# Output scatters that wait for the preceding tile only where the expert differs, and a tile's low first-layer weights subtracted by VectorE alone

## The edit

The semaphore that counts landed scatters becomes two, one for even and one for odd slots. A slot's scatters now always wait for those of two slots before; for those of the slot directly before they wait only where that slot has another expert (or either is a spare one). VectorE works out the count to wait for with the slot table, and GpSimd reads it from there for each slot. Two slots of one expert never hold the same row of the output. The second edit takes the low first-layer weights from GpSimd altogether: VectorE subtracts all 1024 columns in one instruction, and GpSimd's routing scatters of the last two groups are no longer interleaved with that work.

```diff
@@ -113,6 +113,7 @@
         slot_e = sb("slot_e", [P, SLOT_TILES], F32)
         slot_ei = sb("slot_ei", [P, SLOT_TILES], I32)
         slot_row = sb("slot_row", [P, SLOT_TILES], I32)
+        sent_before = sb("sent_before", [P, SLOT_TILES], I32)
...
@@ -233,6 +234,7 @@
         cmp_a = view(at_cmp, SLOT_TILES * E).rearrange("p (s e) -> p s e", e=E)
         cmp_b = view(at_cmp + SLOT_TILES * E, SLOT_TILES * E).rearrange("p (s e) -> p s e", e=E)
         slot_f = view(at_cmp + 2 * SLOT_TILES * E, SLOT_TILES)
+        same_e = view(at_cmp + 2 * SLOT_TILES * E + SLOT_TILES, SLOT_TILES)
...
@@ -246,6 +248,7 @@
         sent = [sem(f"s_sent{r}") for r in range(RINGS)]
         stage_w2 = [sem(f"s_stage_w2_{b}") for b in range(2)]
         xg_in = [sem(f"s_xg_in{r}") for r in range(2)]
+        y_sent = [sem(f"s_y_sent{r}") for r in range(2)]
...
@@ -500,48 +504,36 @@
 
 
 
-            def send_y(s, q, n):
+            def send_y(s, q, n, pair):
+
                 pool.wait_ge(S["y_ready"], 2 * s + 2)
-                if later(s, 1):
-                    pool.wait_ge(S["y_sent"], 32 * s)
+                if later(s, 2):
+                    pool.wait_ge(y_sent[q % 2], 32 * pair)
+                if later(s, 3):
+                    before = pool.value_load(sent_before[0:1, bass.ds(s, 1)], min_val=32, max_val=16 * SLOT_TILES)
+                    pool.wait_ge(y_sent[1 - q % 2], before)
+                elif s:
+                    pool.wait_ge(y_sent[1 - q % 2], 32)
                 carry_waits(n)
                 for h in range(2):
                     pool.indirect_dma_start(out=out[:, :], out_offset=bass.IndirectOffsetOnAxis(y_row[:, q, h:h + 1], 0),
                                             in_=ybuf[:, q % 2, h, :], in_offset=None,
-                                            compute_op=ALU.add).then_inc(S["y_sent"], 16)
-
-            def low_weights(s, b, n):
-
-                pool.wait_ge(S["wcur_high"], s + 1)
-                carry_waits(n)
-                e = pool.value_load(slot_ei[0:1, bass.ds(s, 1)], min_val=0, max_val=E - 1)
-                pool.tensor_tensor(w1cur[:, b, 1, H:EW], w1r[:, bass.ds(e * EW + H, H)], w1cur[:, b, 0, H:EW].bitcast(F32),
-                                   ALU.subtract).then_inc(S["wcur_low1"], 1)
-
-            pool.wait_ge(S["w1_in"], 16 * KD)
-            pool.wait_ge(S["early_table"], 1)
-
-            low_weights(0, 0, 1)
-            low_weights(1, 1, 2)
-            scatter(GROUPS - 2, 0, 4)
-            low_weights(2, 0, 3)
-            low_weights(3, 1, 4)
-            scatter(GROUPS - 2, 4, GROUP)
+                                            compute_op=ALU.add).then_inc(y_sent[q % 2], 16)
+
+            scatter(GROUPS - 2)
             for t in LAST_STORES:
                 q, count = store_of(t)
                 pool.wait_ge(x1_kept[q], count)
             pool.wait_ge(S["rows_zeroed"], 16)
             for s in range(8):
-                send_y(s, s % 4, 2 * s + 5)
-                low_weights(s + 4, s % 2, 2 * s + 6)
+                send_y(s, s % 4, s + 1, s // 2)
                 if s < GROUP:
                     scatter(GROUPS - 1, s, s + 1)
             with pool.Fori(2, SLOT_TILES // 4 - 1) as i:
                 for q in range(4):
-                    send_y(4 * i + q, q, 8 * i + 2 * q + 5)
-                    low_weights(4 * i + q + 4, q % 2, 8 * i + 2 * q + 6)
+                    send_y(4 * i + q, q, 4 * i + q + 1, 2 * i + q // 2)
             for q in range(4):
-                send_y(SLOT_TILES - 4 + q, q, 2 * SLOT_TILES - 3 + q)
+                send_y(SLOT_TILES - 4 + q, q, SLOT_TILES - 3 + q, (SLOT_TILES - 4 + q) // 2)
 
 
         @block.scalar
@@ -832,6 +824,12 @@
                 dve.tensor_reduce(slot_e[:, first:end], cmp_a[:, 0:n, :], AX_X, ALU.add)
                 then(dve.tensor_tensor(cmp_b[:, 0:n, :], cmp_a[:, 0:n, :], jump[:, :].unsqueeze(1).to_broadcast(size), ALU.mult))
                 dve.tensor_scalar(slot_ei[:, first:end], slot_e[:, first:end], float(E - 1), None, ALU.min)
+                lo = max(first, 1)
+                then(dve.tensor_scalar(sent_before[:, lo:end], slot_no[:, lo - first:n], float(first + 1), None, ALU.add))
+                then(dve.tensor_scalar(sent_before[:, lo:end], sent_before[:, lo:end], 1, 5, ALU.logical_shift_right, ALU.logical_shift_left))
+                then(dve.tensor_tensor(same_e[:, lo:end], slot_e[:, lo:end], slot_e[:, lo - 1:end - 1], ALU.is_equal))
+                then(dve.scalar_tensor_tensor(same_e[:, lo:end], slot_e[:, lo:end], float(E), same_e[:, lo:end], ALU.is_lt, ALU.mult))
+                dve.scalar_tensor_tensor(sent_before[:, lo:end], same_e[:, lo:end], -32.0, sent_before[:, lo:end], ALU.mult, ALU.add)
                 then(dve.tensor_reduce(slot_f[:, 0:n], cmp_b[:, 0:n, :], AX_X, ALU.add))
                 then(dve.scalar_tensor_tensor(slot_f[:, 0:n], slot_no[:, 0:n], float(TILE), slot_f[:, 0:n], ALU.mult, ALU.add))
                 if first:
@@ -900,8 +898,8 @@
                     dve.wait_ge(S["h_ready"], KH * (s - 1))
                 dve.tensor_copy(b1cur[:, b, :], b1t[:, bass.ds(e * KH, KH)])
                 dve.wait_ge(S["wcur_high"], s + 1)
-                dve.tensor_tensor(w1cur[:, b, 1, 0:H], w1r[:, bass.ds(e * EW, H)], w1cur[:, b, 0, 0:H].bitcast(F32),
-                                  ALU.subtract).then_inc(S["wcur_low0"], 1)
+                dve.tensor_tensor(w1cur[:, b, 1, :], w1r[:, bass.ds(e * EW, EW)], w1cur[:, b, 0, :].bitcast(F32),
+                                  ALU.subtract).then_inc(S["wcur_low"], 1)
 
             def split_x(s, b):
                 dve.wait_ge(S["xn_ready"], KD * s + KD)
@@ -923,34 +921,34 @@
                 dve.tensor_tensor(htl[:, b, m, :], hbuf[:, b, m, :], hth[:, b, m, :].bitcast(F32),
                                   ALU.subtract).then_inc(S["htl_ready"], 1)
 
-            def softmax(s, q):
+            def softmax(s, q, pair):
 
                 if later(s, 4):
-                    dve.wait_ge(S["y_sent"], 32 * (s - 3))
+                    dve.wait_ge(y_sent[q % 2], 32 * (pair - 1))
                 dve.tensor_copy(y_row[:, q, :], xg[:, q % 2, :, D])
                 dve.wait_ge(S["tanh_ready"], s + 1)
                 if later(s, 4):
                     dve.wait_ge(S["y_ready"], 2 * (s - 3))
                 dve.tensor_scalar(weight[:, q, :], half_tanh[:, q % 2, :], 0.5, 0.5, ALU.mult, ALU.add).then_inc(S["weight_ready"], 1)
 
-            def bias_y(s, q, e):
+            def bias_y(s, q, e, pair):
                 dve.wait_ge(S["y_ps"], 2 * s + 2)
                 dve.wait_ge(S["weight_ready"], s + 1)
                 if later(s, 2):
-                    dve.wait_ge(S["y_sent"], 32 * (s - 1))
+                    dve.wait_ge(y_sent[q % 2], 32 * pair)
                 b = q % 2
                 dve.tensor_tensor(ybuf[:, b, :, :], bank[6 + b][:, :].rearrange("p (h d) -> p h d", h=2),
                                   b2_bc[:, bass.ds(e * D, D)].unsqueeze(1).to_broadcast([P, 2, D]),
                                   ALU.add).then_inc(S["yb_ready"], 1)
 
-            def expert_step(s, q, next_in, experts, last=False):
+            def expert_step(s, q, next_in, experts, pairs, last=False):
 
 
                 b = q % 2
                 if later(s, 2):
                     e = experts[q - 2] if q - 2 in experts else \
                         dve.value_load(slot_ei[0:1, bass.ds(s - 2, 1)], min_val=0, max_val=E - 1)
-                    bias_y(s - 2, (q - 2) % 4, e)
+                    bias_y(s - 2, (q - 2) % 4, e, pairs + (q - 2) // 2)
                 last = last or not later(s, 1)
                 if not last:
                     e = experts[q + 1] = dve.value_load(slot_ei[0:1, bass.ds(s + 1, 1)], min_val=0, max_val=E - 1)
@@ -961,7 +959,7 @@
                     split_x(s + 1, 1 - b)
                 split_h(s, b, 1)
                 if not last:
-                    softmax(s + 1, (q + 1) % 4)
+                    softmax(s + 1, (q + 1) % 4, pairs + (q + 1) // 2)
 
             dve.wait_ge(S["w1_in"], 16 * KD)
             dve.wait_ge(S["b1_in"], 16 * KH)
@@ -969,32 +967,32 @@
             e = dve.value_load(slot_ei[0:1, 0:1], min_val=0, max_val=E - 1)
             low_weights(0, 0, e)
             leads(0, 0, 16)
-            softmax(0, 0)
+            softmax(0, 0, 0)
             split_x(0, 0)
             leads(1, 1, 16)
             e = dve.value_load(slot_ei[0:1, 1:2], min_val=0, max_val=E - 1)
             low_weights(1, 1, e)
-            softmax(1, 1)
+            softmax(1, 1, 0)
             split_x(1, 1)
             dve.wait_ge(S["b2_in"], 16)
             experts = {}
             table_counts(fill, late=True)
             table_sums(late=True)
             for q in (0, 1):
-                expert_step(q, q, 16 * ((q + 1) // 2 + 1), experts)
+                expert_step(q, q, 16 * ((q + 1) // 2 + 1), experts, 0)
             table_rows(EARLY, SLOT_TILES)
             for q in (2, 3):
```

(20 more changed lines are left out.)

## The computation

```python
def reference(x, src, dst, node_vec, ...):
    x = x + _L0_gnn_ref(_layernorm(x, axis=-1), edge_index, node_vec, ...)   # degree features -> relu(feats @ W1 + b1) @ W2 + b2
    x = x + _L0_ffn_ref(_layernorm(x, axis=-1)[None], ...)[0]
    return x

def _L0_ffn_ref(x, gamma, beta, Wr, br, W1, b1, W2, b2):
    ...
    logits = jnp.einsum('bsd,de->bse', xn, Wr) + br
    top_vals, top_idx = jax.lax.top_k(logits, K)                             # K = 2 of E = 8
    w = jax.nn.softmax(top_vals, axis=-1)
    w_full = jnp.einsum('bsk,bske->bse', w, jax.nn.one_hot(top_idx, E, dtype=w.dtype))
    y = jnp.zeros(x.shape[:-1] + (DOUT,), x.dtype)
    for e in range(E):
        h = jax.nn.gelu(jnp.einsum('bsd,dh->bsh', xn, W1[e]) + b1[e], approximate=False)
        y_e = jnp.einsum('bsh,hd->bsd', h, W2[e]) + b2[e]                    # D = 256, H = 512
        y = y + y_e * w_full[..., e, None]
    return y
```

## The kernel as it stood

| | |
|---|---|
| time, median of 3 runs | 708.0 us (709.02, 708.0, 683.87) |
| time of the profiled execution | 682.77 us |
| its span | 680.7 us, mean granted TensorE clock 0.954 |
| busy share of the span | TensorE 81%, VectorE 81%, GpSimd 66%, ScalarE 53% |
| scatters into the output (L509) | 112, 184.6 us busy, 1648 ns each |
| GpSimd's half of the low weights (L518) | 56, 102.7 us busy, 1835 ns each |

### Its profile

The page is one execution under the profiler, slowest core; times in us unless marked ns, Lnnn a source line. Parts: engine busy times, 40 slices in busy tenths (PEclk is TensorE's granted clock), DMA queues, the critical chain, the costliest instruction groups (busy, mean ns, idle before and its releaser), DMA issues. The chain is left out here.

```text
span 680.7 us, 16008 instructions
## 1 busy us (share of the span) xinstructions
PE 551.4 (81%) x4415; PEld 514.2 (76%) x4416; DVE 553.5 (81%) x1190; ACT 358.7 (53%) x791; POOL 448.0 (66%) x437
## 2 busy tenths in 40 slices
PE   4986792999997558888788988998898899799870
PEld 3976682587876557878788988998898789798860
DVE  6999994568777639887889989988998998999940
ACT  0113100375555445666575766766767667667640
POOL 2675850006777778888767777777677677777753
PEclk9999999999999558998899999999999999999995
DMA  8623003614774463655443434434445344344432
GB/s 281 164 69 123 0 1 81 211 59 169 220 232 165 135 203 114 145 136 100 75 70 62 90 64 68 87 63 80 74 67 86 64 69 86 62 72 83 69 40 31
DMA packets 58791, 69.27 MB, mean 102 GB/s; under 512 B 13074, under 2 KB 45019, under 8 KB 58636
## 3 DMA queue, kind: packets, MB, share of 16 engines
q0 software_dynamic: 21344, 27.65, 23.1%
q1 hardware_dynamic: 37420, 41.31, 20.9%
HBM read 32.05 MB, written 36.87 MB: 101 GB/s over the span
## 5 line engine op out<-in xcount | busy, mean ns | idle before, releaser
L509 POOL DMA_INDIRECT out_dram<-arena,y_row x112 | 184.6, 1648 | 34.1 <-issue 33.0
L1121 PE MATMUL bank<-xth,w1cur 128*128 128x256 f32 x448 | 135.3, 302 | 59.0 <-DVE xtl L912 46.1
L617 ACT ACTIVATE hbuf<-bank,b1cur 128x256 f32<-128x256 f32 x224 | 99.4, 470 | 136.2 <-PE bank L1123 136.2
L489 POOL DMA_INDIRECT routed<-arena,dest x98 | 98.8, 1008 | 86.7 <-DVE dest L800 58.4
L1121 PEld LDWEIGHTS bank<-xth,w1cur 128*128 128x128 f32 x448 | 88.5, 198 | 70.1 <-issue 68.3
L1137 PE MATMUL bank<-w2h,hth 128*128 x448 | 130.2, 291 | 0.8 <-DVE htl L923 0.8
L1123 PE MATMUL bank<-xth,w1cur 128*128 128x256 f32 x448 | 129.7, 290 | 0.0
L1122 PE MATMUL bank<-xtl,w1cur 128*128 128x256 f32 x448 | 129.6, 289 | 0.0
L1138 PE MATMUL bank<-w2l,hth 128*128 x448 | 125.7, 281 | 0.0
L1139 PE MATMUL bank<-w2h,htl 128*128 x448 | 125.6, 280 | 0.0
L923 DVE TENSOR_TENSOR htl<-hbuf,hth 128x512 fp32r<-128x512 f32 x112 | 111.3, 993 | 12.5 <-ACT hth L625 10.4
(11 more groups left out here) (174 smaller groups left out, 1020.5 us busy)
## 6 DMA issues: line engine op xcount, KB each, us to landing
xg<-routed SPq DMA_DIRECT2D x56, 259.0 KB, 3.2
arena<-in_x_dram SPq DMA_DIRECT2D x6, 896.0 KB, 7.0
w1r<-in_L_ffn_W_dram SPq DMA_DIRECT2D x2, 2048.0 KB, 12.8
hbuf<-in_L_ffn_W_dram SPq DMA_DIRECT2D x8, 512.0 KB, 3.8
out_dram<-arena SPq DMA_DIRECT2D x7, 512.0 KB, 3.5
routed<-pad_rows SPq DMA_DIRECT2D x9, 259.0 KB, 3.8
out_dram<-arena SPq DMA_DIRECT2D x6, 384.0 KB, 2.6
out_dram<-arena,y_row POOLq DMA_INDIRECT x112, 4.0
```

The costliest lines, as they stand in the source:

```text
L489: pool.indirect_dma_start(out=routed[:, :], out_offset=bass.IndirectOffsetOnAxis(dest[0:rows, g % RINGS, k, j:j + 1], 0), in_=ring[g % RIN ...
L509: pool.indirect_dma_start(out=out[:, :], out_offset=bass.IndirectOffsetOnAxis(y_row[:, q, h:h + 1], 0), in_=ybuf[:, q % 2, h, :], in_offse ...
L617: act.activation(hbuf[:, b, m, :], bank[2 + 2 * b + m // 2][:, (m % 2) * TILE:(m % 2 + 1) * TILE], ACT.Gelu, bias=b1cur[:, b, m:m + 1]).th ...
L1121: pe.matmul(o, w1cur[:, b, 0, cols], xth[:, b, k, :], start=(k == 0), stop=False)
```

## Timing with the edit

The edit saved 6.0% of the run time.

The changed kernel takes 642.56 us (median of 10 runs) against 684.17 us for the kernel before (median of 10, the three from ahead of the prediction among them): the ratio is 0.940 (95% interval 0.937 to 0.942), faster by 6.0%. Of either kernel a few executions take some 25 us longer than the others, at a lower granted clock, like those of 708 and 709 us before; the ratios leave these out.

A forecast was written before the change was run, and what follows sets the result against it. VectorE's chain bounds each slot, then TensorE. Terms sum to 37 us, 646 us against the profiled 682.8, or about 670 if the median falls at the slower times; forecast between, 650 us, range 637 to 675.

The forecast's parts named there:

- TensorE becomes the limit: Expert part: VectorE's chain gets about 1.1 us a slot shorter, more than the 0.75 us that TensorE waits.
- 512 more columns on VectorE cost about 0.55 us: Each slot: VectorE takes over GpSimd's half of the low weights, estimated at 0.55 us, against about 1.7 us excess removed.
- The middle brings 28 us: Middle and end of the expert part: 0.65 us saved in each of some 44 slots, 28 us.
- The waits were given no part in the middle: Middle slots: the gain was put down to VectorE's shorter chain; scatters waiting for landings, 6.4 us apart, counted only at the end.
- 7 us at the start: Start of the expert part: 7 us saved of TensorE's 12.8 us in two waits for GpSimd's half of the weights.
- 4 us at the end: End of the kernel: with no backlog the last scatter finishes some 4 us sooner, though spare slots still wait.
- 2 us for VectorE's extra work on the slot table: Slot table: the extra table work on VectorE costs about 2 us.
- The way to end slower: Whole kernel: a gapless TensorE gets the lower clock for longer, 25 us atop the high times, 725 us; slower 0.02.

## Looking back

### Why the prediction was right, and where its terms were off

**The main cause.** The kernel became 6.0% faster because GpSimd's subtraction of half the low weights no longer stops VectorE once a slot. Before, that subtraction took 1.9 us in each slot, and the VectorE instruction that stood beside it was lengthened by nearly as much: 2.37 us instead of 0.69. VectorE's chain set when TensorE could begin a slot. Such a stop stands in each of the 42 slots from 345 to 642 us, though not always at the low hidden part: that was lengthened in 16 of them, a subtraction of low weights in 4 and a small instruction over 2 or 4 columns in 22. Three of the stops in the kernel before, each VectorE's instruction and then GpSimd's:

```profile
374.61 3.06 DVE L903 TENSOR_TENSOR w1cur<-w1r,w1cur 128x512 fp32r<-128x512 f32 x1
375.22 1.90 POOL L518 TENSOR_TENSOR w1cur<-w1r,w1cur 128x512 fp32r<-128x512 f32 x1
...
504.03 2.37 DVE L923 TENSOR_TENSOR htl<-hbuf,hth 128x512 fp32r<-128x512 f32 x1 [0.51 <-ACT hth L625]
503.93 1.90 POOL L518 TENSOR_TENSOR w1cur<-w1r,w1cur 128x512 fp32r<-128x512 f32 x1
...
524.67 2.20 DVE L892 SCALAR_TENSOR_TENSOR lead<-xg,slot_e 128x2 f32<-128x2 f32 x1 [0.28 <-issue]
524.97 1.87 POOL L518 TENSOR_TENSOR w1cur<-w1r,w1cur 128x512 fp32r<-128x512 f32 x1
```

Put back as idle work that nobody reads or waits for, such a subtraction makes the changed kernel take 706.8 us instead of 642.6; three register reads of GpSimd at the same place, by an estimate about as long, leave it at 644.4 us, and a fill without input (1.66 us), which lengthens VectorE's casts and not its two-input subtractions of 512 columns, makes it 673.8 us. So neither the dependence on GpSimd's half nor the time that GpSimd spends is the cause; GpSimd's access to the on-chip memory beside VectorE's is. Together these runs show the cause; no run kept GpSimd's half and freed VectorE from it.

**TensorE becomes the limit: right.** The prediction said that VectorE's chain would get about 1.1 us shorter, more than TensorE waited. VectorE's busy time in the 50 us from 490 to 540 us comes to 6.4 us a slot before (44.82 us, slots of 7.17 us) and 5.4 after (41.81 us, slots of 6.41 us). TensorE is now busy for 49.1 us of 50 in the middle, 44.6 before, and a slot takes 6.41 us instead of 7.17 (mean of slots 15 to 48).

**512 more columns on VectorE cost about 0.55 us: right.** 0.69 us became 1.23 us.

**The middle brings 28 us: too small.** It brought 36.6 us, 0.78 us in each of 47 slots, where the sum had 0.65 us in 44. The prediction had itself read 0.75 us of waiting in each slot, and took 0.65 without giving a reason.

**The waits were given no part in the middle: this was the step that missed.** The prediction spoke of the relaxed waits only at the end of the kernel. With the weights moved alone and every slot's scatters still waiting for the last ones, the kernel took 662.3 us (0.966); with the waits relaxed alone 689.8 us (1.007); with both 642.6 us (0.940). So relaxing the waits brings nothing (it cost 0.7%) while a slot takes 7.2 us, and it brings 2.6% (6.0% - 3.4%) once the weights are moved. The reason is a closed chain of a tiny addition, two scatters and their landing: about 6.4 us undisturbed, and 6.77 us a slot with the other work beside it. It is hidden under 7.17 us and not under 6.41. With the weights moved alone, that tiny addition starts 2.44 us after the slot's result is ready (0.25 us before), having waited for the landing. The figure of 6.4 us stood in the trace before, at its end, and was used there alone.

**7 us at the start: too large.** The prediction took 7 of the 12.8 us that TensorE waited there for GpSimd's half. Slots 0 to 8 became 2.8 us shorter. The wait of 10.3 us for GpSimd's half is gone, but in its place TensorE waits 8.3 us for the rows of slot 2, whose load is issued only at 248.6 us (247.5 us before); the wait for GpSimd's half had hidden that one. As waits from 225 to 300 us of the changed kernel:

```profile
PE bank L1105 <- DMA xg<-routed: 8.3, 1, 8.3
```

**4 us at the end: nothing.** The prediction let the last scatters finish 4 us sooner, with no backlog. From the last slot's low input part to the end it is 30.5 us before and 30.7 after: the last slots are spare ones, and each waits for the landing of the one before.

**2 us for VectorE's extra work on the slot table: too large.** Slot 0 begins 0.4 us later.

**The way to end slower did not come.** It was that a TensorE without gaps would be granted the lower clock for longer; its 725 us is not the sum of what it names, since 708 and 25 make 733. In every 50 us stretch from 340 to 590 us the granted clock is 1.00 after (2.4 GHz), as it was before.

The terms amounted to 37 us and the traces differ by 38.8 us: a middle that was 8.6 us too small made up for a start, an end and a table that were 6.8 us too favourable. That they nearly cancel is luck. The forecast of 650 us lay above its own sum, since it allowed for a median near the higher times before; the measured 642.6 us is nearer to the sum's 646.

### What to carry to other kernels

Where VectorE is near the critical path, look in the trace for its longest instances of one form: if they coincide with a GpSimd instruction over many columns, that work is not free on GpSimd, whatever waits for it, and may be cheaper on VectorE itself (here 0.54 us instead of 1.7 us a slot). Before a limit is lifted, add up every closed chain that the loop has, waits for landings included: the next longest is the new limit, and an edit that is worth nothing alone may be worth 2.6% after it, as the relaxed waits were here.

### What the runs showed of the hardware

GpSimd's fill, which reads nothing, lengthened VectorE's casts of 512 float32 columns from 0.43 us to 1.36 us on average and left its two-input subtractions at 0.69 us; GpSimd's two-input subtraction stopped both kinds (two-input ones to 2.07 and 2.97 us, casts to 1.77 and 2.57 us: means of the trace in which nobody waits for that subtraction, the first figure where GpSimd's is recorded as starting first, the second where VectorE's is; 2.07 is of four instances, 2.97 of one). The scatters, which are also issued on GpSimd, lengthened none of VectorE's 512-column subtractions beyond 0.77 us, but casts beside them took 0.52 us.

The Trainium skill, page "SBUF — State Buffer", section "Who interferes with whom", says that a VectorE instruction with two inputs in this memory contends with a GpSimd instruction that reads it and not with one that only writes it, and that copies and casts can enter a mode in which they contend with GpSimd in any case. The traces of the fill and of the subtraction agree on both points, with the numbers just given. The same section says that one of the two then waits for the other's whole instruction; the trace agrees where the low hidden part took 2.37 us beside a subtraction of 1.90 us, instead of 0.69. The recorded starts do not tell which of the two goes first: the VectorE instructions that are recorded as starting before GpSimd's are the longer ones, and GpSimd's subtraction at 503.93 us is recorded as starting 0.43 us before the end of the scatter ahead of it. When GpSimd's hold on the memory begins is therefore not shown.

GpSimd's 512-column subtraction took 1.26 us at 244.7 us in the kernel before, while VectorE stood still, and 1.9 us in the middle part. That VectorE lengthens it is not shown: at 257.7 and 259.3 us it took 1.28 and 1.25 us too, beside a cast and a subtraction of VectorE that took 1.66 and 1.77 us instead of 0.42 and 0.69.
